# Attention scores by 32-row TensorE tiles over stacked keys, with two heads in one exponential and a shared ring of three PSUM pairs

### What does this kernel compute?

```python
q = (x @ Wq + bq).reshape(b, t, 16, 16)
k = (x @ Wk + bk).reshape(b, t, 4, 16)
v = (x @ Wv + bv).reshape(b, t, 4, 16)
q = q * cos + rotate_half(q) * sin
k = k * cos + rotate_half(k) * sin
qg = q.reshape(b, t, 4, 4, 16)
attn = jnp.einsum('bikgd,bjkd->bkgij', qg, k) * 16 ** -0.5
attn = jnp.where(causal, attn, jnp.finfo(dt).min)
p = jax.nn.softmax(attn.astype(jnp.float32), axis=-1).astype(dt)
out = jnp.einsum('bkgij,bjkd->bikgd', p, v).reshape(b, t, 256)
return out @ Wo
```

### Which lines change?

The padded key copies `kz`, their zeroing on GpSimd and their DMAs go. The keys of all tokens stay in `kstack`, where each group's key head lies four times on the partitions, 32 partitions to a copy, and a score matmul takes only the 32 partitions of its head, of the queries and of the keys. Scores for an exponential are made for two heads side by side in a PSUM pair, and one activation takes exp of 128x2x512 (narrower on the diagonal); the buffers `pexp` become half as many and twice as wide. The two matmuls of a pair come one after the other, and the mask matmuls of the diagonal behind both. The three PSUM pairs form one ring for maxima and exponentials in the order of the plan: `score_pair` waits until what was made three scores back has been read.

```diff
@@ constants
-PEXP = 12
+PEXP = 6
...
@@ exp_tiles(s)
     qb, hs = s // G, heads_at_once(s)
     return [(kt, h0 + r, max(kt - TB * qb, 0) * P)
-            for h0 in range(0, R, hs) for kt in range(TB * qb + TB) for r in range(hs)]
+            for h0 in range(0, R, hs) for kt in range(TB * qb + TB) for r in range(0, hs, 2)]
...
@@ attention_plan()
-        n = len(exp_tiles(s)) // 2
+        n = len(exp_tiles(s))
...
-            plan.append(("exp", s, 2 * i))
+            plan.append(("exp", s, i))
             for item in later:
                 item[0] -= 1
             if s < NS - 2:
                 issue_maxima(begin[s + 1] + LEAD + (i + 1) * (begin[s + 2] - begin[s + 1]) // n)
             else:
                 issue_maxima(begin[NS - 1] + LEAD + (i + 1 + n * (s - NS + 2)) * len(max_tiles(NS - 1)) // LAST_PAIRS)
-            plan.append(("exp", s, 2 * i + 1))
...
@@ sandwich_kernel
+    scores = [x for x in plan1 if x[0] in ("max", "exp")]
+    score_no = {it: i for i, it in enumerate(scores)}
...
-        kstack = sb(r2, "kstack", [P, G, B], BF16)
+        kstack = sb(r2, "kstack", [P, G, T], BF16)
...
-        kz = sb(r2, "kz", [P, G, R, T], BF16)
-
-        xn_tile = lambda b, t: (xn[:, t, :] if b == 0 else
-                                kz[:, b - 1, t // 2, B * (NB - 1) + D * (t % 2):B * (NB - 1) + D * (t % 2 + 1)])
+        xn_later = sb(r2, "xn_later", [P, NB - 1, TB, D], BF16)
+
+        xn_tile = lambda b, t: xn[:, t, :] if b == 0 else xn_later[:, b - 1, t, :]
...
-        pexp = [sb(r2, f"pexp{i}", [P, B], BF16) for i in range(PEXP)]
+        pexp = [sb(r2, f"pexp{i}", [P, 2, B], BF16) for i in range(PEXP)]
...
@@ sync_stage1
-                if it == ("kT", 0, 0):
-
-                    sp.wait_ge(S["misc_drained"], misc_no[it] + 1)
-                    sp.wait_ge(S["zeroed"], 1)
-                    for r in range(R):
-                        sp.dma_start(kz[HP * r:HP * (r + 1), 0:2, r, 0:B],
-                                     kstack[HP * r:HP * (r + 1), 0:2, :]).then_inc(S["kz_first"], 16)
-                elif it[0] == "kT" and it[2] == 1:
-                    b = it[1]
-                    g0 = 0 if b else 2
-
-                    sp.wait_ge(S["misc_drained"], misc_no[it] + 1)
-                    sp.wait_ge(S["zeroed"], b + 1)
-                    for r in range(R):
-                        sp.dma_start(kz[HP * r:HP * (r + 1), g0:G, r, B * b:B * (b + 1)],
-                                     kstack[HP * r:HP * (r + 1), g0:G, :]).then_inc(S["kz_loaded"], 16)
-                elif it[0] == "prep13":
+                if it[0] == "prep13":
...
@@ gpsimd_stage1
-            def zero_block(b):
-                if b == 1:
-                    nc.gpsimd.memset(qtok[1][:].bitcast(U32), 0).then_inc(S["padded"], 1)
-                    pool.wait_ge(S["padded"], 2)
-                nc.gpsimd.memset(kz[:, :, :, B * b:B * (b + 1)].bitcast(U32), 0).then_inc(S["zeroed"], 1)
-                pool.wait_ge(S["zeroed"], b + 1)
-
...
-                        zero_block(0)
                         link(nc.gpsimd.memset(minus_half[:], -0.5))
-                        zero_block(1)
+                        nc.gpsimd.memset(qtok[1][:].bitcast(U32), 0).then_inc(S["padded"], 1)
+                        pool.wait_ge(S["padded"], 2)
                 elif it[0] == "rope" and it[1] >= 2:
-                    if it[1:] == (NB - 1, 0):
-                        pool.wait_ge(S["misc_full"], misc_no[("xT", NB - 1)] + 1)
-                        zero_block(NB - 1)
                     rope(pool, link, *it[1:])
-                elif it == ("qT", 3):
-                    zero_block(2)
...
@@ vector_stage1
-                                            pair[max_no[it] % 2][:, :, 0:w], AX.X, ALU.max
+                                            pair[score_no[it] % 3][:, :, 0:w], AX.X, ALU.max
...
@@ scalar_stage1
-                    if b and h == 0:
-                        act.wait_ge(S["kz_first"], 16 * R)
-                        act.wait_ge(S["kz_loaded"], 16 * R * b)
-                    cp(kstack[:, 2 * h:2 * h + 2, :], misc_bf_of(it)).then_inc(S["misc_drained"], 1)
+                    cp(kstack[:, 2 * h:2 * h + 2, B * b:B * (b + 1)], misc_bf_of(it)).then_inc(S["misc_drained"], 1)
...
-                    nc.scalar.activation(pexp[n % PEXP][:, c0:B], pair[2][:, n % 2, c0:B], ACT.Exp,
+                    nc.scalar.activation(pexp[n % PEXP][:, :, c0:B], pair[score_no[it] % 3][:, :, c0:B], ACT.Exp,
                                          scale=DH ** -0.5).then_inc(S["exp_done"], 1)
...
@@ tensor_stage1
+            def score_pair(it):
+
+                k = score_no[it]
+                if k >= 3:
+                    was = scores[k - 3]
+                    if was[0] == "max":
+                        pe.wait_ge(S["max_read"], max_no[was] + 1)
+                    else:
+                        pe.wait_ge(S["exp_done"], exp_no[was] + 1)
+                return pair[k % 3]
...
-                        if s < 2:
-                            pe.wait_ge(S["kz_first"], 16 * R)
-                        else:
-                            pe.wait_ge(S["kz_loaded"], 16 * R * (qb + 1))
-                    n = max_no[it]
-                    if n >= 2:
-                        pe.wait_ge(S["max_read"], n - 1)
-                    ps = pair[n % 2]
+                        pe.wait_ge(S["misc_drained"], misc_no[("kT", qb, g // 2)] + 1)
+                    ps = score_pair(it)
                     diag = c == qb
                     for j in range(2):
-                        m = mm(ps[:, j, 0:w], qt[s % 2][:, P * t:P * (t + 1)], kz[:, g, 2 * pr + j, B * c:B * c + w],
+                        rows = slice(HP * (2 * pr + j), HP * (2 * pr + j + 1))
+                        m = mm(ps[:, j, 0:w], qt[s % 2][rows, P * t:P * (t + 1)], kstack[rows, g, B * c:B * c + w],
                                start=True, stop=not diag)
-                        if diag:
-                            m = mm(ps[:, j, w - P:w], ident_b[:], mask_q[:], start=False, stop=True)
+                    for j in range(2 if diag else 0):
+                        m = mm(ps[:, j, w - P:w], ident_b[:], mask_q[:], start=False, stop=True)
                     m.then_inc(S["max_full"], 1)
                 elif kind == "exp":
                     s, i = it[1:]
                     qb, g = divmod(s, G)
                     kt, r, c0 = exp_tiles(s)[i]
-                    n = exp_no[it]
                     half = r // heads_at_once(s)
                     if kt == 0 and r % heads_at_once(s) == 0:
                         pe.wait_ge(S["misc_drained"], misc_no[("qmT", s, half)] + 1)
-                    if n >= 2:
-                        pe.wait_ge(S["exp_done"], n - 1)
-                    ps = pair[2][:, n % 2, c0:B]
+                    ps = score_pair(it)
                     diag = kt >= TB * qb
-                    m = mm(ps, kz[:, g, r, P * kt:P * (kt + 1)], qmt[(s + half) % 2][:, c0:B],
-                           start=True, stop=not diag)
-                    if diag:
-                        m = mm(ps[:, 0:P], ident_b[:], mask_k[:], start=False, stop=True)
+                    for j in range(2):
+                        rows = slice(HP * (r + j), HP * (r + j + 1))
+                        m = mm(ps[:, j, c0:B], kstack[rows, g, P * kt:P * (kt + 1)], qmt[(s + half) % 2][rows, c0:B],
+                               start=True, stop=not diag)
+                    for j in range(2 if diag else 0):
+                        m = mm(ps[:, j, c0:c0 + P], ident_b[:], mask_k[:], start=False, stop=True)
                     m.then_inc(S["exp_full"], 1)
                 elif kind == "pv":
                     s, j = it[1:]
                     qb, g = divmod(s, G)
                     hs = heads_at_once(s)
-                    tiles = exp_tiles(s)[hs * j:hs * (j + 1)]
-                    n = exp_no[("exp", s, hs * j)]
-                    pe.wait_ge(S["exp_done"], n + hs)
+                    tiles = exp_tiles(s)[hs // 2 * j:hs // 2 * (j + 1)]
+                    n = exp_no[("exp", s, hs // 2 * j)]
+                    pe.wait_ge(S["exp_done"], n + hs // 2)
                     if j == 0 and s:
                         pe.wait_ge(S["o_evac"], s)
-                    for k, (kt, r, c0) in enumerate(tiles):
-                        m = mm(o_ps[HP * r:HP * (r + 1), c0:B], v[:, kt, HP * g:HP * (g + 1)],
-                               pexp[(n + k) % PEXP][:, c0:B], start=(kt == 0), stop=(kt == TB * qb + TB - 1))
+                    for k, (kt, r0, c0) in enumerate(tiles):
+                        for r in (r0, r0 + 1):
+                            m = mm(o_ps[HP * r:HP * (r + 1), c0:B], v[:, kt, HP * g:HP * (g + 1)],
+                                   pexp[(n + k) % PEXP][:, r - r0, c0:B],
+                                   start=(kt == 0), stop=(kt == TB * qb + TB - 1))
                     m.then_inc(S["pv_done"], 1)
```

(7 more changed lines are left out.)

### What does the profiler show before the change?

The page is one execution under the profiler, slowest core; times in us unless marked ns, Lnnn a source line. Parts: engine busy times, 40 slices in busy tenths (PEclk is TensorE's granted clock), DMA queues, the critical chain, the costliest instruction groups (busy, mean ns, idle before and its releaser), DMA issues.

```text
span 941.2 us, 13347 instructions
## 1 busy us (share of the span) xinstructions
PE 823.2 (87%) x4689; PEld 515.4 (55%) x4740; DVE 631.3 (67%) x1150; ACT 557.7 (59%) x1047; POOL 406.3 (43%) x445
## 2 busy tenths in 40 slices
PE   1477799889888989999988998989989999999994
PEld 0244344434333333433325876768768778778883
DVE  7877888888888989999704566576774474462211
ACT  1156498769878779899895455545533443443322
POOL 6101759105930304000002566357656665756763
PEclk9689899999999999999999999999999999999998
DMA  3001000200001000000000000013111011011000
GB/s 96 23 1 24 13 34 1 68 1 1 3 22 46 1 1 1 25 22 1 1 1 1 23 23 24 21 59 108 60 46 45 23 46 46 23 46 45 23 0 22
DMA packets 20306, 25.18 MB, mean 27 GB/s; under 512 B 2800, under 2 KB 18672, under 8 KB 19216
## 3 DMA queue, kind: packets, MB, share of 16 engines
q1 hardware_dynamic: 20240, 24.34, 8.2%
HBM read 20.07 MB, written 2.16 MB: 24 GB/s over the span
## 4 chain that ended last, share of the span: by engine, by line
PE 54%; DVE 27%; ACT 8%; issue 6%; POOL 4%; DMA 1%; SPq 0%; ACTq 0%; POOLq 0%; DVEq 0%
DVE pmax L742 12%; PE pair L935 10%; PE pair L918 8%; PE pair L1426 4%; PE pair L1427 4%; PE pair L1428 4%; PE tail L950 3%; PE pair L1389 3%; ACT pexp L821 3%; PE pair L1390 3%; PE pair L1391 3%; PE pair L1420 2%; PE pair L1421 2%; DVE dtmp L692 1%; POOL act L1136 1%
## 5 line engine op out<-in xcount | busy, mean ns | idle before, releaser
L821 ACT ACTIVATE pexp<-pair 128x512 bf16<-128x512 f32 (+3 forms) x640 | 322.5, 534 | 80.8 <-PE pair L938 55.0
L742 DVE TENSOR_REDUCE pmax<-pair 128x2 f32<-128x1024 f32 (+3 forms) x320 | 327.4, 1060 | 57.1 <-PE pair L918 36.9
L935 PE MATMUL pair<-qmt,kz 128*128 128x512 bf16 (+3 forms) x611 | 212.0, 355 | 14.9 <-ACT pexp L821 8.3
L918 PE MATMUL pair<-kz,qt 128*128 128x512 bf16 (+3 forms) x618 | 177.2, 357 | 34.0 <-DVE pmax L742 25.5
L1263 DVE TENSOR_TENSOR act<-act,pair 128x512 f32<-128x512 f32 x96 | 65.8, 686 | 189.5 <-ACT act L1176 189.4
L1107 POOL TENSOR_TENSOR hid<-act,hid 128x512 fp32r<-128x512 f32 x96 | 125.5, 1308 | 136.3 <-ACT hid L1148 136.3
L1148 ACT ACTIVATE hid<-act 128x512 fp32r<-128x512 f32 x96 | 60.5, 630 | 142.9 <-POOL act L1136 120.6
L935 PEld LDWEIGHTS pair<-qmt,kz 128*128 128x128 bf16 x640 | 62.4, 98 | 128.6 <-ACT pexp L821 93.1
L640 POOL TENSOR_TENSOR sdb<-veb,half 128x4 bf16<-128x4 bf16 x12 | 12.4, 1032 | 225.1 <-DVE veb L684 225.1
L1136 POOL TENSOR_TENSOR act<-act,wb 128x512 f32<-128x512 f32 x64 | 88.4, 1381 | 46.7 <-DVE act L1263 46.7
L918 PEld LDWEIGHTS pair<-kz,qt 128*128 128x128 bf16 x640 | 58.6, 100 | 80.0 <-DVE pmax L742 45.1
(11 more groups left out here) (199 smaller groups left out, 1390.7 us busy)
## 6 DMA issues: line engine op xcount, KB each, us to landing
wb<-router_rows SPq DMA_DIRECT2D x8, 1024.0 KB, 4.6
stage<-in_wg SPq DMA_DIRECT2D x8, 256.0 KB, 2.7
stage<-in_wu SPq DMA_DIRECT2D x8, 256.0 KB, 3.0
stage<-in_wd SPq DMA_DIRECT2D x8, 256.0 KB, 5.1
out_x<-x SPq DMA_DIRECT2D x4, 512.0 KB, 2.9
kz<-kstack SPq DMA_DIRECT2D x12, 128.0 KB, 2.4
x<-in_x SPq DMA_DIRECT2D x4, 256.0 KB, 3.3
stage<-in_w1t SPq DMA_DIRECT2D x2, 512.0 KB, 4.0
```

Of the source, the lines that this page charges most:

```text
L742: nc.vector.tensor_reduce(pmax[s % 2][:, R * t + 2 * pr:R * t + 2 * pr + 2, c], pair[max_no[it] % 2][:, :, 0:w], AX.X, ALU.max).then_inc(S ...
L821: nc.scalar.activation(pexp[n % PEXP][:, c0:B], pair[2][:, n % 2, c0:B], ACT.Exp, scale=DH ** -0.5).then_inc(S["exp_done"], 1)
L918: m = mm(ps[:, j, 0:w], qt[s % 2][:, P * t:P * (t + 1)], kz[:, g, 2 * pr + j, B * c:B * c + w], start=True, stop=not diag)
L935: m = mm(ps, kz[:, g, r, P * kt:P * (kt + 1)], qmt[(s + half) % 2][:, c0:B], start=True, stop=not diag)
```

### How long did it take before?

| what | value |
|---|---|
| time, median of 3 runs | 945.74 us (943.51 to 946.23) |
| span of the profiled execution | 941.2 us |
| PE busy | 823.2 us (87%), 4689 matmuls |
| PE weight loads busy | 515.4 us (55%) |
| DVE busy | 631.3 us (67%) |
| ACT busy | 557.7 us (59%) |
| POOL busy | 406.3 us (43%) |

### Did it help?

Change in run time: +7.8%.

The kernel takes 1019.34 us (median of 4 runs, 1014.34 to 1022.53) against 945.11 us before: the ratio is 1.078 (95% interval 1.0743 to 1.0815), so it is slower by 7.8%. The profiled execution spans 1014.9 us. The last sums of attention leave PSUM at 569 us instead of 500 us, and the second stage behind takes about what it took, some 445 against 441 us: the loss lies in attention.

What follows compares the result with a forecast made beforehand. Attention was taken as bound by VectorE from 60 to 400 us, then by ScalarE to 525 us. Savings of 24 and 14 us, with the second stage unchanged, made 38 us: 908 us, range 878 to 942.

Steps and rivals of the forecast that it cites:

- the row tiles shorten TensorE's turns: In attention, the two score matmuls of a pair overlap on TensorE and take about 0.25 us instead of 0.43.
- the sum: Attention: VectorE's limit gives back 24 us until 400 us, ScalarE's 14 us until 525 us; together 38 us.
- the slower case: Attention: row tiles don't overlap or TensorE's clock halves, 1.34 us against VectorE's 1.22, near 990 us; slower had chance 0.15.
- half a turn with V: At half clock in attention, half of four matmuls with V takes 0.17 us at full speed, within the 1.34 us.
- VectorE's idle time comes back: From 60 to 400 us, 24 of VectorE's 47 us idle are given back, as ScalarE and TensorE hold it less.
- The coupling: From 60 to 400 us, the shared ring couples the engines more; counted within the 24 us, without its own size.
- the wide exponentials save 54 us of ScalarE's time: Attention: two heads take 1030 ns for 1198, 320 pairs save 54 us; some 85 pairs from 400 us save 14.

### Why was the prediction wrong?

The forecast was 908 us, 38 us faster, with a range of 878 to 942 us; the kernel took 1019 us, 74 us slower.

**The main cause.** With the scores on 32-row tiles, TensorE ran at its lower clock, 1.2 GHz, through nearly all of attention. Granted clock: 0.97 to 1.00 in attention before, 0.50 to 0.53 from 132 to 560 us after. Score matmuls of 512 columns: 386 to 388 ns before, 593 to 599 after; and matmuls that the change didn't touch went the same way, the products with V from 389 to 598 ns and the mask matmuls from 223 and 229 to 299 and 297 ns. Putting the matmuls back to 128 partitions against zero-padded keys, with all else as changed, brought the clock back and the time from 1019.3 to 956.6 us: 63 of the 74 us. VectorE's wait for the scores of maxima follows: 53.3 us before, 119.9 us after, and 63.9 us with the matmuls put back. With the row tiles as the only change the kernel took 1100.6 us, its score matmuls at 606 ns.

**The height of the matmuls made the difference, at the same busy share.** While the clock was down, TensorE was busy for about 90% of the time, as much as before the change (88 to 91%). A filler matmul of 32 rows and 512 columns ahead of every score pair left the clock at half (1193 us). A filler of the same length over 128 rows lifted it for parts of attention, in which the same 32-row matmul took 385 instead of 603 ns (1136 us); with two such fillers the clock stayed at full from 100 to 690 us, and the second filler's 640 matmuls cost no time at all (1134 us). The padded zeros of the kernel before did work that no result needed, and kept the clock up. What TensorE did before the clock rose points the same way: at 362 and 448 us in the changed kernel, at 414 us with the row tiles as the only change, and at 470 and 469 us with one filler of 128 or of 32 rows, it rose less than 2 us after the end of two float32 matmuls over all 128 rows, which together take about 2 us. Not every such pair brought a rise (the one at 350 us in the changed kernel didn't), and a rise at 123 us came without one.

The Trainium skill, "TensorE: Matmul & The Clock Gate", section "What's actually happening", says that the half-rate clock is the default and that the engine's activity releases it, by "how busy the PE has been recently". The trace agrees on the two levels. It disagrees if busy is read as time: in the run with one filler of 128 rows, at 77 of 80 us busy, the clock stood at 0.50 in one window and at 1.00 in another.

**Step: the row tiles shorten TensorE's turns, to about 0.25 us for a pair.** The overlap was right: two took 0.54 us where one alone took 0.53 at the same clock. At the full clock, in the run with two fillers, a pair took 0.32 us behind a full-height matmul, longer than the 0.25 us of the forecast. What failed is the assumption of the sum that the clock stays at 0.97 to 1.00: it fell to 0.50 to 0.53. And TensorE's time wasn't in the forecast's sum, which took VectorE and then ScalarE for the limit, although TensorE was busier than either before the change (298.6 of 340 and 113.7 of 125 us). The Trainium skill, on the page "TensorE: Matmul & The Clock Gate", section "Why this matters for your kernels", advises slicing matmuls of few rows at the 32-row groups so that they run at once; the trace agrees that they do, and adds that here they took the clock down with them.

**Step: the slower case.** The prediction named it: if the clock falls to half, a maximum, an exponential and half a turn with V take 1.34 us, and the time goes to some 990 us. The sum was nearly right: from 473.33 to 476.58 us of the chain after, two such turns took 3.25 us, of which the masks took 0.66, so 1.30 us a turn without them. Its terms erred both ways, and part of the agreement is luck: a pair took 0.43 to 0.54 us for the 0.50 reckoned, half a turn with V 0.27 for 0.34. The 29 us missing weren't traced one by one; the sum left out the masks (0.33 us for two), the transposes and the ring's waits. The forecast gave all that ends slower a chance of 0.15 together; no row of the kernel before showed what the clock does over 32-row matmuls.

**Step: VectorE's idle time comes back, 24 us of it, because ScalarE and TensorE hold it less.** Wrong also at the full clock. With full-height matmuls and the ring, and the exponentials split into one head each, the kernel took 960.4 us, 1.7% more than before, and VectorE waited 68.0 instead of 53.3 us for scores of maxima. With three pairs in one order each stream's scores wait for the other engine's reading: those for maxima 61.3 us for exponentials, those for exponentials 56.2 us for maxima. The coupling had been named and then counted too low. What share belongs to the ring, and what to the pairing of heads that goes with it, wasn't separated.

**Step: the wide exponentials save 54 us of ScalarE's time, 14 us of them on the path.** One took 1022 ns, as reckoned (1030). The saving was mis-sized all the same: exponentials of one head in a row took 0.58 and not 0.60 us each, and all of them together kept ScalarE busy for 322.5 us before and 281.2 us after, 41 us less. Little of it was seen to reach the end: with the ring and the full clock, splitting each wide exponential into two again put 19.8 us back on ScalarE and cost some 4 us of time. What the other half was worth isn't shown.

**What stays open.** The runs don't separate the height of a single matmul from how much of the array works over time; and with one filler of 128 rows the same order of matmuls ran for some 200 us at either level of the clock. How fast row tiles with the ring would be if the clock held without fillers wasn't tried. With full-height matmuls the ring and the wide exponentials already were slower than the kernel before by 1.2%, so shorter turns would first have had to win that back.

### What carries over to other kernels?

Before cutting a matmul to fewer rows of the array in a stage that TensorE nearly fills, count the loss of its clock as a likely case and price all of the stage's matmuls at half speed; zeros that keep all 128 rows at work can be the cheaper form. Judge the clock by the duration of a known matmul, not by the busy share. And when two consumers shared one producer with buffers of their own, merging the buffers into one ring ties each consumer to the other's pace: here the ring, with the pairing that goes with it, cost 1.7%, and with the larger instruction that it allowed the kernel was still 1.2% slower.

### What did the runs show of the hardware that was not expected?

- TensorE can be busy for 90% and more of a stretch and stay at 1.2 GHz when most of its busy time goes to matmuls 32 rows high (283 of 388 us from 132 to 560 us, at 0.50 to 0.53).
- More work can be free: 640 further matmuls of 128 rows by 512 columns took the clock to full for all of attention, and the time from 1135.8 to 1134.1 us, one run each.
- The clock column reads 1.00 ahead of the record's first entry, up to 123 us in one run and up to 414 us in another, while matmuls of 512 columns took 603 and 606 ns there.
